# An immediate scale in the exponential, and each TensorE job moved ahead of the next scores

### What is the reference?

```python
x = L0_attn_x                                   # (4, 1024, 128), float32
xn = _layernorm(x, axis=-1)
# attention, 16 heads of 8, q and k normalised with rms_norm and weights qn_w, kn_w
qkv = (xn @ Wqkv.T + bqkv).reshape(B, S, 3, H, HD)
q, k, v = (qkv[:, :, 0], qkv[:, :, 1], qkv[:, :, 2])
q = rms_norm(q, qn_w)
k = rms_norm(k, kn_w)
...
scores = jnp.einsum('bhsd,bhtd->bhst', q, k) * (1.0 / np.sqrt(HD))
attn = jax.nn.softmax(scores, axis=-1)
out = jnp.einsum('bhst,bhtd->bhsd', attn, v)
s = out.transpose(0, 2, 1, 3).reshape(B, S, D) @ Wproj.T + bproj
# gated feed-forward, weights are integers times 1/127, HIDDEN = 384
h = jax.nn.silu(xn @ wg.T) * (xn @ wu.T)
g = _silu(h @ wd.T)
x = x + s * g
```

### Which lines change?

The exponential of the main path takes its scale as the constant SCORE_SCALE instead of reading it from a tensor with one value per partition. That tensor had been zero where the general path is to be taken; instead VectorE now works out a power of two from the bound of the norm weights, multiplies q's norm weights with its inverse, and the general path's exponential multiplies it back. ScalarE no longer waits for the bound. On TensorE, in every step, the scores of the next step are now issued after the job instead of before it.

```diff
--- before.py
+++ after.py
@@ -46,6 +46,8 @@
 GROUPS = 2 * STEPS
 PARTS = 2
 HIGH_BITS = 0xFFFFF000
+EXPONENT = 0x7F800000
+INVERSE = 2130706432.0
 ROWS = PARTS * PARTS * HD
 KROWS = ROWS + PARTS
 QUAD = 4
@@ -143,8 +145,9 @@
         bproj_b = sb("bproj_b", [P, D])
         norm_w = sb("norm_w", [P, 2])
         norm_rows = sb("norm_rows", [P, 2, HD])
-        bound = sb("bound", [P, HD + 2])
+        bound = sb("bound", [P, HD + 3])
         unsafe = sb("unsafe", [P, 1], I32)
+        shrink = sb("shrink", [P, 2])
         exp_scale = sb("exp_scale", [P, 1])
         w_ffn = sb("w_ffn", [P, 3, HIDDEN])
 
@@ -695,10 +698,6 @@
                         weigh_v(n - 1, i)
                     elif post:
                         weigh_v(STEPS - 1, i - 1)
-                    if n < STEPS - 1:
-                        score_step(n + 1, i)
-                    elif i < UNITS - 1:
-                        score_step(0, i + 1)
                     for name, arg in jobs.at(n):
                         if (n, name, arg) in PREP_JOBS:
                             prep_job(name, arg, i + 1, jobs, first_ws, main)
@@ -710,6 +709,10 @@
                         down([DOWN_STEPS[n]], jobs)
                     if first and n < 2:
                         down([2 + n], first_jobs, 1)
+                    if n < STEPS - 1:
+                        score_step(n + 1, i)
+                    elif i < UNITS - 1:
+                        score_step(0, i + 1)
 
             score_step(0, 0)
             run_bodies(body)
@@ -738,8 +741,8 @@
                     act.wait_ge(g_av, n + 1)
                     for t in range(KT):
                         act.wait_ge(g_tile, n * KT + t + 1)
-                        nc.scalar.activation(probs[:, t, 0, :], scores[:, t % 2, 0, :], ACT.Exp, scale=SCORE_SCALE
-                                             ).then_inc(g_probs, 1)
+                        nc.scalar.activation(probs[:, t, 0, :], scores[:, t % 2, 0, :], ACT.Exp,
+                                             scale=exp_scale[:]).then_inc(g_probs, 1)
 
             def square(jobs, ws, s):
                 act.wait_ge(s.free, jobs.filled("qkv", T - 1))
@@ -764,7 +767,6 @@
             early_gate_tanh(0)
             early_gate_tanh(1)
             y_tanh(first_jobs)
-            act.wait_ge(bound_ready, 1)
             act.wait_ge(second.q_split, 1)
 
             def body(i, jobs, post, prep, first):
@@ -779,7 +781,7 @@
                     if not first or g >= PRING:
                         act.wait_ge(probs_used, i * STEPS + (g - PRING) // 2 + 1)
                     nc.scalar.activation(probs[:, g % PRING, :, :], scores[:, (i * GROUPS + g) % SRING, :, :], ACT.Exp,
-                                         scale=exp_scale[:]).then_inc(probs_ready, 1)
+                                         scale=SCORE_SCALE).then_inc(probs_ready, 1)
 
             run_bodies(body)
             general_path(act, run_general)
@@ -999,9 +1001,18 @@
             nc.vector.tensor_scalar(bound[:, HD + 1:HD + 2], bound[:, HD:HD + 1],
                                     -1.0 if force_general else SAFE_BOUND / HD ** 0.5, None, ALU.is_le)
             dve.drain()
-            nc.vector.tensor_scalar(exp_scale[:], bound[:, HD + 1:HD + 2], SCORE_SCALE, None, ALU.mult)
-            nc.vector.tensor_scalar(unsafe[:], bound[:, HD + 1:HD + 2], -1.0, 1.0, ALU.mult, ALU.add
-                                    ).then_inc(bound_ready, 1)
+            nc.vector.tensor_scalar(unsafe[:], bound[:, HD + 1:HD + 2], -1.0, 1.0, ALU.mult, ALU.add)
+            nc.vector.tensor_scalar(bound[:, HD + 2:HD + 3], bound[:, HD + 1:HD + 2], -1.0, 1.0, ALU.mult, ALU.add)
+            nc.vector.tensor_scalar(bound[:, HD:HD + 1].bitcast(U32), bound[:, HD:HD + 1].bitcast(U32), EXPONENT, None,
+                                    ALU.bitwise_and)
+            dve.drain()
+            nc.vector.scalar_tensor_tensor(shrink[:, 0:1], bound[:, HD:HD + 1], bound[:, HD + 2:HD + 3],
+                                           bound[:, HD + 1:HD + 2], ALU.mult, ALU.add)
+            dve.drain()
+            nc.vector.tensor_scalar(exp_scale[:], shrink[:, 0:1], SCORE_SCALE, None, ALU.mult)
+            nc.vector.tensor_scalar(shrink[:, 1:2].bitcast(I32), shrink[:, 0:1].bitcast(I32), -1.0, INVERSE,
+                                    ALU.mult, ALU.add)
+            dve.drain().then_inc(bound_ready, 1)
 
             dve.wait_ge(x_first, 2 * 16)
             x_sums(range(2 * T))
@@ -1061,6 +1072,7 @@
             dve.wait_ge(w_loaded, W_DMAS * 16)
             first_job("xT", 0)
             second_job("xT", 0)
+            nc.vector.tensor_tensor(norm_w[:, 0:1], norm_w[:, 0:1], shrink[:, 1:2], ALU.mult)
             for t in range(T):
                 first_job("qkv", t)
                 second_job("qkv", t)
```

### What does the profiler show before the change?

How to read it: one execution, slowest core, us unless ns; L and a number is a source line. 1 busy time by engine, 2 the same in 40 slices (tenths; PEclk the granted TensorE clock), 3 DMA queues, 4 the chain that set the end, 5 groups by cost and what they waited for, 6 DMA issues and landing times.

```text
span 609.3 us, 9730 instructions
## 1 busy us (share of the span) xinstructions
PE 509.2 (84%) x3532; PEld 155.8 (26%) x3532; DVE 309.8 (51%) x835; ACT 538.8 (88%) x531; POOL 64.2 (11%) x161
## 2 busy tenths in 40 slices
PE   1969899889997999879997999879988877787773
PEld 1445222222231222222232222322232211121111
DVE  5786559783872659363772659364781200020002
ACT  0204899999999999999999999999999999999993
POOL 3530011000400011000400011000400000000000
PEclk9989999999999999999999999999998999999998
DMA  7057001300027001300017101400016200010000
GB/s 212 1 203 280 2 1 70 122 18 19 1 77 269 19 1 63 128 19 18 1 70 260 36 1 46 146 18 18 2 70 226 68 18 18 17 36 2 1 0 20
DMA packets 25698, 39.53 MB, mean 65 GB/s; under 512 B 2224, under 2 KB 11312, under 8 KB 25648
## 3 DMA queue, kind: packets, MB, share of 16 engines
q1 hardware_dynamic: 24064, 37.75, 18.1%
q10 hardware_dynamic: 1584, 1.12, 0.6%
HBM read 20.00 MB, written 18.87 MB: 64 GB/s over the span
## 4 chain that ended last, share of the span: by engine, by line
ACT 40%; PE 28%; issue 16%; DVE 12%; DVEq 1%; DMA 1%; ACTq 0%; POOL 0%
ACT probs L781 39%; PE heads_o L687 10%; PE scores L674 6%; PE misc L556 5%; DVE a_xT L857 4%; PE misc L542 3%; PE misc L564 1%; DVE a_xn L829 1%; DVE heads_t L956 1%; DVE post_room L952 1%; DVE post_room L971 1%; DMA norm_rows<-in_kn_w 1%; ACT tanh_y L760 1%; PE misc L572 1%; ACT tanh_gate L756 0%
## 5 line engine op out<-in xcount | busy, mean ns | idle before, releaser
L781 ACT ACTIVATE probs<-scores,exp_scale 128x1024 f32<-128x1024 f32 x512 | 521.7, 1163 | 18.0 <-PE scores L674 14.5
L687 PE MATMUL heads_o<-probs,v_ring 128*32 128x512 f32 x2048 | 274.0, 607 | 57.5 <-ACT probs L781 56.8
L674 PE MATMUL scores<-q_ring,k_ring 32*128 32x512 f32 x1024 | 129.8, 496 | 11.6 <-ACT probs L781 9.0
L674 PEld LDWEIGHTS scores<-q_ring,k_ring 32*128 32x128 f32 x1024 | 49.4, 181 | 230.9 <-ACT probs L781 202.2
L956 DVE STREAM_TRANSPOSE heads_t<-heads_o 128x512 f32<-128x512 f32 x32 | 22.9, 715 | 139.7 <-PE heads_o L687 139.7
L687 PEld LDWEIGHTS heads_o<-probs,v_ring 128*32 128x32 f32 x2048 | 40.7, 108 | 153.0 <-ACT probs L781 113.2
L857 DVE STREAM_TRANSPOSE a_full<-a_sq 32x128 f32<-32x128 f32 x192 | 58.1, 302 | 3.0
L556 PE MATMUL misc<-a_xT,w_ffn 128*128 128x512 f32 x72 | 40.5, 644 | 4.4 <-DVE post_room L971 3.0
L461 POOL TENSOR_TENSOR a_sq<-a_qk 128x1024 f32<-128x1024 f32 x6 | 11.4, 1892 | 254.4 <-DVE v_all L901 254.4
L564 PE MATMUL misc<-w_ffn,gate 128*128 128x128 f32 x192 | 31.3, 308 | 3.8 <-DVE gate L932 3.8
L486 POOL COPY v_ring<-v_all 128x32 f32<-128x32 f32 x128 | 22.5, 228 | 87.9 <-PE heads_o L687 83.3
(11 more groups left out here) (82 smaller groups left out, 249.4 us busy)
## 6 DMA issues: line engine op xcount, KB each, us to landing
q_ring<-q_rows SPq DMA_DIRECT2D x32, 256.0 KB, 4.7
k_ring<-k_rows SPq DMA_DIRECT2D x16, 512.0 KB, 5.5
q_rows<-a_parts SPq DMA_DIRECT2D x14, 512.0 KB, 4.3
k_rows<-a_parts SPq DMA_DIRECT2D x14, 512.0 KB, 3.7
x_all<-in_x SPq DMA_DIRECT2D x8, 256.0 KB, 7.4
out<-joined_x SPq DMA_DIRECT2D x8, 256.0 KB, 2.3
k_rows<-post_room SPq DMA_DIRECT2D x2, 512.0 KB, 3.9
q_rows<-post_room SPq DMA_DIRECT2D x2, 512.0 KB, 8.9
```

The lines of the kernel that those rows point to most:

```text
L674: last = nc.tensor.matmul(scores[:, (g + j // 2) % SRING, j % 2, :], k_ring[rows, q, t * P:(t + 1) * P].bitcast(F32R), q_ring[rows, q, :]. ...
L687: last = nc.tensor.matmul(heads_o[j * VW:(j + 1) * VW, :], v_ring[:, q, t, j, :], probs[:, (2 * n + j // 2) % PRING, j % 2, :], start=t == ...
L781: nc.scalar.activation(probs[:, g % PRING, :, :], scores[:, (i * GROUPS + g) % SRING, :, :], ACT.Exp, scale=exp_scale[:]).then_inc(probs_r ...
```

### How long did it take before?

| what | value |
|---|---|
| median of 3 runs | 610.89 us (609.58 to 612.5) |
| the profiled execution | 611.12 us, span 609.3 us |
| ACT busy | 538.8 us (88%) |
| PE busy | 509.2 us (84%) |
| DVE busy | 309.8 us (51%) |
| POOL busy | 64.2 us (11%) |
| exponentials, ACT L781, x512 | 521.7 us busy, 18.0 us idle before them |
| granted TensorE clock, mean | 0.987 |

### What happened to the run time?

Change in run time: +1.7%.

The changed kernel takes 621.5 us as the median of four runs (619.67 to 622.28), against 610.25 us for the kernel before (the median of four runs, 609.58 to 612.5). The ratio is 1.0173, with a 95% interval of 1.0137 to 1.021. It is slower, by 11 us: the interval lies wholly above 1, but 2% lies inside it, so whether the loss reaches 2% is open. The profiled execution took 621.96 us with a span of 620.2 us, and the granted TensorE clock has the same mean as before, 0.987.

The account below looks back on a forecast made before the run. ScalarE's exponentials set the pace, TensorE the job steps; some 610 us plus 21 for six units, less 5 to 6 for the last two, plus 1 at the start made 627, centred on 623, range 606 to 636.

Parts of the forecast that it names:

- The step with a lone job: Job ahead of scores: V 1.00, job 1.05, scores 0.51, signals 0.15, about 2.7 us against 1.9; eight near 21 us.
- The exponential gets 0.055 us shorter: ScalarE's 512 exponentials with an immediate scale: 0.055 us less each, 28 us if ScalarE stayed the limit throughout.
- The seven gate and qkv steps: Steps in a row in a prepared unit: already TensorE's, 16.9 us from first gate job to a V, and keep that.
- A unit took 67.0 us before: Prepared unit with jobs: 70.6 us with the change against 67.0 before; six such units add 21 us.
- The last two units: The two units at the end, nearly without jobs: give back 5 to 6 us.
- The start adds about 1 us: Start of the kernel: about 1 us added for the bound and the first jobs.
- the way to the other side: Scale's read costs 0.09 us or more, plain steps shorten to 1.8 us, stalls halve: 602 us; faster given 0.17.

### Why was the prediction right?

The prediction said 623 us with a range of 606 to 636, slower; 621.5 us was measured, against 610.25 before. In what follows a unit is one of eight blocks of 512 rows with 32 steps each, V is short for the matmuls of a step that weigh V, a plain step has no job, and a lone job has a plain step before and behind it.

**The main cause.** Putting the job ahead of the next scores keeps ScalarE, the engine that sets the pace, waiting for scores. The two halves of the change were taken one at a time: the immediate scale alone makes 591.7 us out of 611.4 (measured beside it), and the order alone 646.7 us. With the fast exponential the order costs 621.5 - 591.7 = 29.8 us; with the slow one 646.7 - 611.4 = 35.3 us. The scale is worth 19.6 us with the old order and 25.2 with the new one. The change is slow because it joins a gain of some 20 us to a loss of some 30. The mean granted clock lay between 0.984 and 0.991 in the profiled runs of all six kernels, and doesn't go with their times.

**How the order costs time.** The scores have three group buffers in PSUM, the memory that TensorE writes to, so the scores of the next step can be made as soon as the first exponential of this step is done, and must be there when the second one ends. What lies between V and the scores on TensorE uses up that margin at once; what lies behind the scores only delays the next V, and ScalarE doesn't need V until much later. TensorE in the changed kernel, an up job (L559) and the plain step behind it:

```profile
374.21 1.07 PE L690 MATMUL heads_o<-probs,v_ring 128*32 128x512 f32 x8 [0.41 <-ACT probs L783]
...
375.20 1.12 PE L559 MATMUL misc<-a_xT,w_ffn 128*128 128x512 f32 x2
...
376.26 0.50 PE L677 MATMUL scores<-q_ring,k_ring 32*128 32x512 f32 x4
...
376.69 1.06 PE L690 MATMUL heads_o<-probs,v_ring 128*32 128x512 f32 x8
...
377.89 0.51 PE L677 MATMUL scores<-q_ring,k_ring 32*128 32x512 f32 x4
...
378.81 1.06 PE L690 MATMUL heads_o<-probs,v_ring 128*32 128x512 f32 x8 [0.41 <-ACT probs L783]
```

TensorE gets to the scores only 2.05 us after V began. Later it waits 0.41 us for the exponentials, since their scores came late: the two engines idle in turn. In the kernel with only the immediate scale, the same two steps:

```profile
357.58 1.07 PE L690 MATMUL heads_o<-probs,v_ring 128*32 128x512 f32 x8
358.78 0.50 PE L677 MATMUL scores<-q_ring,k_ring 32*128 32x512 f32 x4
359.21 1.12 PE L559 MATMUL misc<-a_xT,w_ffn 128*128 128x512 f32 x2
360.27 1.06 PE L690 MATMUL heads_o<-probs,v_ring 128*32 128x512 f32 x8
361.26 0.51 PE L677 MATMUL scores<-q_ring,k_ring 32*128 32x512 f32 x4
361.70 1.06 PE L690 MATMUL heads_o<-probs,v_ring 128*32 128x512 f32 x8
```

There TensorE has no wait ahead of a V, and the pair takes 4.12 us instead of 4.60 on TensorE. Both kernels run the same number of instructions (9738); some 0.49 us per up job is lost to the turn-taking. The Trainium skill, page "PSUM — Partial Sum Buffer", section "Engine vs sequencer instructions", says that matmuls start and complete in program order; the trace agrees: an exponential that starts at 374.05 frees the scores' buffer at about 375.1, yet the job of 1.12 us placed ahead runs first, and the scores start at 376.26.

**Point by point.**

- *The step with a lone job comes to 2.7 us, eight of them to near 21 us a unit.* Right. Measured 2.77 us with up and 2.58 with down, 21.4 us taking the projection as an up job. With those jobs alone put behind the scores again the kernel took 604.6 us, 16.9 less.
- *The exponential gets 0.055 us shorter, 28 us in all if ScalarE stayed the limit.* Too small. The interval in plain stretches went from 1.005 to 0.918 us (and the median duration from 1124 to 1037 ns), so 0.087 us each and 45 us for 512. It was taken from the interval after a tanh of 1536 columns that reads SBUF, less 0.42 us for 512 columns, but the exponential reads PSUM. The trace before has a tanh of the same width from PSUM too, and it is 34 ns shorter (1484 against 1450 ns), near to what the forecast interval of 0.95 us is above the measured 0.918:

```profile
L756 ACT ACTIVATE tanh_gate<-gate 128x1536 f32<-128x1536 f32 x6 | 8.9, 1484 | 0.0
L752 ACT ACTIVATE tanh_gate<-scores 128x1536 f32<-128x1536 f32 x2 | 2.9, 1450 | 16.7 <-DVE gate L932 16.0 <-PE scores L629 0.7
```

  The Trainium skill, page "ScalarE: Activation LUTs", section "What ACT_TABLE_LOAD costs", gives about 93 ns for each pointer operand of one value per partition; the interval here fell by 87.
- *The seven gate and qkv steps are TensorE's already and keep their 16.9 us.* Too small. A unit of 71.9 us less 21.4 for lone jobs, 31.3 for 17 plain steps of 1.84 and 0.5 for a tanh leaves 18.7 us on ScalarE. TensorE's V of the first gate job's step and of the plain step behind the row, in the kernel before and in the changed one:

```profile
339.30 1.06 PE L687 MATMUL heads_o<-probs,v_ring 128*32 128x512 f32 x8
...
357.09 1.06 PE L687 MATMUL heads_o<-probs,v_ring 128*32 128x512 f32 x8
```

```profile
353.61 1.06 PE L690 MATMUL heads_o<-probs,v_ring 128*32 128x512 f32 x8 [0.41 <-ACT probs L783]
...
355.67 1.12 PE L559 MATMUL misc<-a_xT,w_ffn 128*128 128x512 f32 x2 [0.99 <-DVE post_room L973]
...
372.10 1.06 PE L690 MATMUL heads_o<-probs,v_ring 128*32 128x512 f32 x8
```

  So the row took 17.8 us already before. The 16.9 ran from the first gate job to the V at 358.54, which leaves out the 2.31 us ahead of that job (V, scores and a wait for VectorE) and takes in a plain step of 1.45 us instead. The row did not keep its time either: it grew to 18.5 us. The first gate job waits for VectorE's join in any order (0.58 us of TensorE before, 0.99 after), and ScalarE waits there with it: 0.73 us before, 1.45 us with the immediate scale alone, 1.89 us with both. Putting that job alone behind the scores gave back only 2 us of the whole kernel; it then stood ahead of the next step's scores, and ScalarE waited 2.21 us there.
- *A unit took 67.0 us before.* It took 68.9, read from one tanh of y to the next; 67 was the width of the stretches in which the trace was read, not of a unit. This error and that of the row of seven nearly cancel, which is luck: 3.6 us more per unit were forecast, and 3.0 were measured.
- *The last two units, nearly without jobs, give back 5 to 6 us.* Too small, as the exponential's gain was: from the last tanh of y to the end of the span it is 145.0 us before and 135.5 after, 9.5 less.
- *The start adds about 1 us.* Near: the first exponential starts 0.7 us later (54.2 to 54.9), with four small VectorE instructions more for the bound and one on q's weights (835 to 840 on the pages). VectorE starts the statistics of x behind them 0.8 us later than before (6.19 to 6.98 us).

The spans add up: 0.7 us at the start, 19.7 more from the first exponential to the last tanh of y (410.1 to 429.8 us), and 9.5 less behind it make 10.9, the difference of 609.3 and 620.2. The prediction's own sum was some 610 + 1 + 21 less 5 to 6, or 627 us; it moved to 623 because the exponential might gain nearer 0.08 us, as it did.

So the direction and its mechanism were right, and the size is in part luck, since errors offset each other: the exponential gained more than forecast, the row of jobs lost more, and a unit before was longer than assumed. Of the way to the other side that the prediction named (602 us), the first half came true, a gain of about 0.09 us per exponential; the second, that the stalls halve, did not, since the steps with a lone job took 2.77 and 2.58 us.

**What stays open.** With only the gate and qkv jobs in front of the scores the kernel is still 12.9 us slower than with none. In the units read that is 68.68 us against 66.95, about half of it in the gap at the first gate job (2.29 against 1.45 us) and the rest in the gaps at the jobs behind it. That the latter is the same loss of margin as with lone jobs, and the former that loss plus the wait for VectorE, fits the traces, but no run took the two apart.

### What carries over to other kernels?

When one engine feeds the engine that sets the pace through a shallow ring, let it issue the feeding work first and the filler behind it, in each step; here a filler of 1.1 us in front of the scores made its step 0.93 us longer than a plain one (2.77 against 1.84), and behind them 0.44 (a pair of 4.12 us less two plain steps). A kernel that moves two things at once should be timed with each alone: here a gain of 3.3% (591.7 us) was hidden in a change that measures 1.7% slower. And the length of a repeated unit is read between two instances of the same instruction, as is that of a row of steps inside it.

### What was not expected of the hardware?

VectorE's product for q's norm weights has one column, like those for the bound, and took far longer. The timeline of the changed kernel (start us, us), VectorE and GpSimd:

```profile
6.35 0.22 DVE L1009 SCALAR_TENSOR_TENSOR shrink<-bound 128x1 f32<-128x1 f32 x1
...
15.13 3.13 POOL L460 TENSOR_SCALAR w_ffn<-probs 128x1152 f32<-128x1152 int32 x1 [9.72 <-DMA bproj_b<-in_bproj]
...
16.29 1.75 DVE L1075 TENSOR_TENSOR norm_w<-norm_w,shrink 128x1 f32<-128x1 f32 x1
```

The product of one column took 1.75 us, beside 0.22 us for a similar one at the start, while GpSimd scaled the feed-forward weights (15.13 us, for 3.13 us). The product ran beside that scaling in each of the four kernels that have it, and it always ended 0.22 or 0.23 us before the scaling did, however late that was:

| kernel | product starts, lasts | GpSimd's scaling ends |
|---|---|---|
| changed | 16.29, 1.75 | 18.26 |
| lone jobs behind the scores | 16.29, 1.78 | 18.30 |
| immediate scale alone | 16.32, 1.94 | 18.48 |
| first gate job behind the scores | 16.39, 2.11 | 18.73 |

So the product's length follows GpSimd's instruction and not its own work. That it was held up by GpSimd is read from these times; no run removed the overlap. It stands in the start only, and the first exponential is 0.7 us late in all.

The duration of an exponential is not its price. In the kernel before, the exponentials between 200 and 460 us last 1115 ns by the median and those from 470 to 590 us, where TensorE has hardly a job, 1302 ns, though they still start 1.005 us apart; in the changed kernel the two medians are 1032 and 1089 ns. What the immediate scale is worth is read from the interval, 1005 to 918 ns. Why the records get longer was not looked into.
